# Dealing out the queued matmuls of a transformer block evenly over the attention steps of each tile

### What does this kernel compute?

```python
x = z
x = x + attn_a(ln(x))   # q,k,v = ln(x) @ w(1024x64) @ fc(64x1024) + b; 16 heads of 64; @ fco + b
x = x + ffn(ln(x))      # gelu(ln(x) @ w1(1024x4096) + b1) @ w2(4096x1024) + b2
x = x + attn_b(ln(x))   # qkv = ln(x) @ w_qkv(1024x3072); 16 heads of 64; @ w_proj + b
x = x + ffn(ln(x))      # the same w1, w2
# attention: softmax(q k^T / 8) v over all 2048 keys
```

### Which lines change?

The function `level` puts the queued units into the 64 slots so that each slot gets about the same number of matmuls (COST), in the given order, a part not before its first slot. In the first half a tile's down projection ends after 52 of its 64 units, and the rest, with the third layer norm, moves to the start of the next tile (or into `between`). The "apply" units are interleaved with "proj", "kb" or "down" units. In the second half 22 "down" units in place of 20 are carried over. One "nrm" of each tile moves from its third step to its sixth. The matmuls and the other engines' operations are the same in kind and number.

```diff
--- before.py
+++ after.py
@@ -17,6 +17,7 @@
 KC = 16
 NPAIR = 8
 EPS = 1e-5
+DOWN_A, DOWN_B = 52, 42
 NSLOT = 6
 VW = 192
 
@@ -112,41 +113,76 @@
     return s
 
 
+COST = {"proj": 8, "up": 8, "kb": 8, "vb": 8, "down": 4, "qb": 4, "stat": 16}
+
+
+def level(slots, parts):
+
+    todo = [(lo, un) for lo, units in parts for un in units]
+    cost = [COST.get(un[0], 0) for lo, un in todo]
+    i = 0
+    for g in range(64):
+        share = sum(cost[i:]) / (64 - g)
+
+        done = 0
+        while i < len(todo) and todo[i][0] <= g and (
+                g == 63 or done + cost[i] / 2 <= share or not cost[i]):
+            slots[g].append(todo[i][1])
+            done += cost[i]
+            i += 1
+
+
+def proj_units(u, old=None):
+
+    for e in range(8):
+        if old is not None:
+            yield "apply", 3, old, e
+        yield "proj", u, e
+        yield "prep", 2, u, e
+
+
+def applies_with(u, units):
+
+    units = list(units)
+    for c in range(8):
+        yield from units[c * len(units) // 8:(c + 1) * len(units) // 8]
+        yield "apply", 2, u, c
+
+
 def fill_a(v):
 
     u = v - 1
     s = [[] for _ in range(64)]
+    parts = []
+    if u:
+        parts.append((0, down_units(u - 1, DOWN_A, 64)))
+        parts.append((0, [("stat", 3, u - 1)]))
+        parts.append((3, proj_units(u, u - 1)))
+        parts.append((6, [("stat", 2, u)]))
+        parts.append((6, applies_with(u, kb_units(u - 1))))
+        parts.append((6, (("vb", u - 1, i) for i in range(8))))
+    else:
+        parts.append((3, proj_units(u)))
+        parts.append((10, [("stat", 2, u)]))
+        parts.append((12, (("apply", 2, u, c) for c in range(8))))
+    parts.append((15, (("up", u, i) for i in range(32))))
+    if u == 1:
+        parts.append((15, qb_units(0)))
+    parts.append((15, down_units(u, 0, DOWN_A)))
+    level(s, parts)
     next_q(s, v)
-    if u:
-        spread(s, 0, 4, kb_units(u - 1))
-    spread(s, 4, 8, (("proj", u, e) for e in range(8)))
-    for e in range(8):
-        s[4 + e // 2 + 1].append(("prep", 2, u, e))
-    s[10].append(("stat", 2, u))
-    spread(s, 12, 16, (("apply", 2, u, c) for c in range(8)))
-    if u:
-        spread(s, 9, 15, (("vb", u - 1, i) for i in range(8)))
-    s[18].extend(("up", u, i) for i in range(32))
-    if u == 1:
-        s[18].extend(qb_units(0))
-    spread(s, 19 if u != 1 else 22, 58, down_units(u, 0, 64))
-    s[59].append(("stat", 3, u))
-    spread(s, 60, 64, (("apply", 3, u, c) for c in range(8)))
     return s
 
 
 def between():
+    yield from down_units(2, DOWN_A, 64)
+    yield "stat", 3, 2
+    yield from proj_units(3, 2)
     yield from kb_units(2, 0, 4)
-    for e in range(8):
-        yield "proj", 3, e
-        yield "prep", 2, 3, e
-    yield from kb_units(2, 4, 6)
     yield "stat", 2, 3
-    yield from kb_units(2, 6, 8)
+    yield from applies_with(3, kb_units(2, 4, 8))
     for i in range(4):
         yield "vb", 2, i
-    for c in range(8):
-        yield "apply", 2, 3, c
     for i in range(32):
         yield "up", 3, i
     yield from down_units(3, 0, 64)
@@ -171,16 +207,15 @@
         spread(s, 21, 42, qb_units(2))
         spread(s, 42, 62, qb_units(3))
         return s
-    carry = list(down_units(u - 1, 44, 64)) if u > 4 else []
-    spread(s, 0, 2, carry[:4])
-    spread(s, 2, 10, (("proj", u, e) for e in range(8)))
-    for e in range(8):
-        s[2 + e + 1].append(("prep", 2, u, e))
-    s[11].append(("stat", 2, u))
-    spread(s, 13, 17, (("apply", 2, u, c) for c in range(8)))
-    spread(s, 10, 19, carry[4:])
-    s[20].extend(("up", u, i) for i in range(32))
-    spread(s, 21, 64, down_units(u, 0, 44))
+    parts = []
+    carry = list(down_units(u - 1, DOWN_B, 64)) if u > 4 else []
+    parts.append((0, carry[:8]))
+    parts.append((3 if u > 4 else 2, proj_units(u)))
+    parts.append((8, [("stat", 2, u)]))
+    parts.append((8, applies_with(u, carry[8:])))
+    parts.append((13, (("up", u, i) for i in range(32))))
+    parts.append((13, down_units(u, 0, DOWN_B)))
+    level(s, parts)
     return s
 
 
@@ -189,15 +224,11 @@
     yield "rcp", 63, 0
     yield "rcp", 63, 1
     yield "nrm", 63
-    yield from down_units(6, 44, 52)
-    for e in range(8):
-        yield "proj", u, e
-        yield "prep", 2, u, e
-    yield from down_units(6, 52, 56)
+    yield from down_units(6, DOWN_B, 50)
+    yield from proj_units(u)
+    yield from down_units(6, 50, 56)
     yield "stat", 2, u
-    yield from down_units(6, 56, 64)
-    for c in range(8):
-        yield "apply", 2, u, c
+    yield from applies_with(u, down_units(6, 56, 64))
     for i in range(32):
         yield "up", u, i
     yield from down_units(u, 0, 64)
@@ -212,9 +243,12 @@
             p = 8 * u + g // 8 - 1
             if p >= 0 and p != 31 and g % 8 < 2:
                 yield "rcp", p, g % 8
-            if p >= 0 and p != 31 and g % 8 == 2:
+            first = u > 0 and u != 4 and g // 8 == 1
+            if p >= 0 and p != 31 and g % 8 == 2 and not first:
                 yield "nrm", p
             yield from slots[g]
+            if first and g % 8 == 5:
+                yield "nrm", p
         if u == 3:
             yield "rcp", 31, 0
             yield "rcp", 31, 1
```

### What did one profiled run look like?

How to read it: one execution, slowest core, us unless ns; L and a number is a source line. 1 busy time by engine, 2 the same in 40 slices (tenths; PEclk the granted TensorE clock), 3 DMA queues, 4 the chain that set the end, 5 groups by cost and what they waited for, 6 DMA issues and landing times.

```text
span 2475.3 us, 33082 instructions; the slowest of 8 cores (2469.8 to 2475.3 us)
## 1 busy us (share of the span) xinstructions
PE 2177.9 (88%) x10160; PEld 836.8 (34%) x10160; DVE 994.0 (40%) x1400; ACT 1419.0 (57%) x1564; POOL 209.9 (8%) x361
## 2 busy tenths in 40 slices
PE   3576889998989989998898688889999999999799
PEld 1222224333333333432343222224333433333344
DVE  5677660446413464135503134460345134323410
ACT  2276764765636756575231277774886587568230
POOL 0000000011200012000201311100100010000000
PEclk8699999999999999999999899999999999999999
DMA  8043644684342343322544733314434443443234
GB/s 192 1 86 77 136 95 145 154 176 148 102 145 77 103 155 105 122 92 96 154 145 140 223 111 122 104 65 136 141 128 136 149 143 123 156 142 98 82 125 134
DMA packets 78532, 307.08 MB, mean 124 GB/s; under 512 B 12000, under 2 KB 12128, under 8 KB 76384
## 3 DMA queue, kind: packets, MB, share of 16 engines
q1 hardware_dynamic: 46032, 163.64, 21.2%
q0 software_dynamic: 29072, 132.93, 20.0%
q10 hardware_dynamic: 3264, 8.39, 1.0%
HBM read 296.26 MB, written 59.77 MB: 144 GB/s over the span
## 4 chain that ended last, share of the span: by engine, by line
PE 73%; DVE 10%; issue 8%; ACT 7%; DMA 1%; POOL 0%; DVEq 0%; ACTq 0%; SPq 0%; POOLq 0%
PE F L707 18%; PE F L723 17%; PE S L541 9%; PE PO L556 9%; PE PO L557 7%; ACT PB L739 6%; PE F L658 5%; DVE TMP L928 3%; PE F L669 2%; PE F L684 2%; PE F L694 1%; DVE ST L1026 1%; PE F L586 1%; PE F L580 1%; DVE OC L856 1%
## 5 line engine op out<-in xcount | busy, mean ns | idle before, releaser
L739 ACT ACTIVATE PB<-S,EB 128x1024 bf16<-128x1024 f32 x512 | 536.2, 1112 | 197.2 <-PE S L543 185.0
L739 ACT ACTIVATE PB<-S,EBB 128x1024 bf16<-128x1024 f32 x512 | 537.5, 1111 | 109.1 <-PE S L543 108.6
L723 PE MATMUL F<-HID,WR 128*128 128x512 bf16 x2048 | 485.7, 379 | 2.1 <-ACT HID L819 2.1
L707 PE MATMUL F<-XN,WR 128*128 128x512 bf16 x2048 | 452.5, 383 | 16.8 <-DVE XN L930 11.5
L541 PE MATMUL S<-QT,KB 64*128 64x512 bf16 x1024 | 349.5, 388 | 107.6 <-ACT PB L739 91.4
L556 PE MATMUL PO<-PB,VR 128*128 128x512 bf16 x1024 | 400.1, 391 | 14.5 <-DVE OC L856 9.7
L557 PE MATMUL PO<-PB,VR 128*128 128x512 bf16 x1024 | 395.9, 387 | 0.0
L543 PE MATMUL S<-QT,KB 64*128 64x512 bf16 x1024 | 353.5, 392 | 0.0
L819 ACT ACTIVATE HID<-F,bcols 128x512 bf16<-128x512 f32 x256 | 175.6, 687 | 258.5 <-PE F L707 258.4
L707 PEld LDWEIGHTS F<-XN,WR 128*128 128x128 bf16 x2048 | 201.0, 98 | 266.9 <-issue 31.2
L723 PEld LDWEIGHTS F<-HID,WR 128*128 128x128 bf16 x2048 | 199.4, 98 | 244.5 <-issue 6.3
(11 more groups left out here) (114 smaller groups left out, 1457.2 us busy)
## 6 DMA issues: line engine op xcount, KB each, us to landing
WR<-w_b SPq DMA_DIRECT2D x256, 512.0 KB, 4.0
WR<-wqkv_b SPq DMA_DIRECT2D x48, 512.0 KB, 4.9
VR<-vb_h POOLq DMA_DIRECT2D x32, 768.0 KB, 4.9
w_b<-w POOLq DMA_DIRECT2D x32, 512.0 KB, 6.2
KB<-kb_h POOLq DMA_DIRECT2D x32, 512.0 KB, 4.7
KB<-ka_h POOLq DMA_DIRECT2D x24, 512.0 KB, 5.1
xs_h<-XR POOLq DMA_DIRECT2D x4, 2048.0 KB, 9.3
XR<-xs_h POOLq DMA_DIRECT2D x4, 2048.0 KB, 11.0
```

The lines of the kernel that those rows point to most:

```text
L707: t = pe.matmul(ps[:, :], w[:, o:o + 128], chunk(XN, dc), start=(dc == 0), stop=(dc == 7))
L723: t = pe.matmul(ps[:, :], w[:, o:o + 128], chunk(HID, uc), start=(uc == 0), stop=(uc == 31))
L739: act.activation(PB[:, (s % 4) * 1024:(s % 4) * 1024 + 1024], SB[s % 2][:, :], AF.Exp, bias=(EB if u < 4 else EBB)[:, col:col + 1], scale= ...
```

### What were the times without the change?

| | us |
|---|---|
| median of 3 runs | 2476.54 |
| lowest, highest | 2475.66, 2513.03 |
| the profiled execution: its own time | 2476.37 |
| the profiled execution: its span, slowest core | 2475.3 |
| TensorE busy (88% of the span) | 2177.9 |
| ScalarE busy (57%) | 1419.0 |
| VectorE busy (40%) | 994.0 |
| granted TensorE clock, mean of a core | 0.963 to 0.967 of full speed |

### Faster or slower?

The kernel now needs 12.3% more time.

The changed kernel takes 2785.39 us (median of 4 runs, 2775.31 to 2962.44), the kernel before 2476.59 us in the same comparison. The ratio is 1.1235 with a 95% interval of 1.1197 to 1.1273: about 309 us slower. Experiments are compared by their ratio to the kernel before, because a median can hold disturbed runs and the ratio doesn't.

A forecast was written before the change was run, and what follows sets the result against it. TensorE was taken to bound the kernel, so only its idle time and lowered clock could be gained: 55 us idle plus 5 us clock, less 14 us of new waits, leaves 46 us and 2430 us, between 2402 and 2462.

The forecast's parts named there:

- ScalarE is never waited for: In steps with down units beside attention, ScalarE is 70% busy and TensorE idles only 0.3 us in 100.
- the 14 us that the sum set for all new waits: Cost of GELUs queuing behind two exponentials before freeing banks, and of residuals, reciprocals and applies meeting on VectorE: 14 us.
- 55 us of idle time and 5 us of clock come back, 46 us net: TensorE regains about 30, 9, 10 and 6 us in four stretches, perhaps 5 us of clock, less 14 us of waits.
- the 6 us that were forecast for the work after the last attention step: From 2300 to 2400 us, about 6 of TensorE's 17.4 us idle come back; applies and projection residuals still cost VectorE time.
- the up units came from a slot that was full anyway: Spreading the up projection takes matmuls from an already full slot and gives them to steps without queued matmuls.
- The way to the slower side: TensorE waits 0.3 us for one of two banks in some 380 steps: 114 us, 2530 us in all; slower's chance 0.05.

### Why was the prediction wrong?

The forecast was 2430 us (2402 to 2462), with 0.05 for slower by over 2%; the kernel took 2785.39 us. The main cause is that ScalarE has to load another function table whenever a GELU follows an exponential or an exponential a GELU. With the 32 GELUs of a tile (each follows an "up" unit of 8 matmuls) in one slot there were 16 loads in the whole kernel. With the up units dealt out over 21 to 32 steps of a tile there are 338, each 1283 ns. With the same order and Identity in place of GELU, which needs no load, the kernel took 2434 to 2456 us instead of 2785.39, and the kernel before with the same replacement 2468.78.

**That ScalarE is never waited for (70% busy, 0.3 us of TensorE idle in 100): right for the stretch it was read from, wrong for the steps to come.** This is the step that failed, and with it the 14 us that the sum set for all new waits. The sum had no term for table loads, without a reason given; they cost about 340 us. The 70% were read in steps with exponentials alone and carried over to steps that have a GELU as well. Two exponentials and a GELU, 2 x 1.11 and 0.69 us, are indeed less than the 3.3 us of matmuls in such a step, and the prediction counted nothing else. The trace shows 2.57 us of loads more, a step of 5.43 us and ScalarE busy for 148 of 150 us. About 2.1 us too much in each of 167 steps with up units would make some 350 us (an estimate, a little high, because some of these steps in tiles 2 and 3 have up to 24 matmuls); taking the loads away gave back about 340 us. Less the 8 us that the same replacement gave back in the kernel before, and less the 23 us that the even order is worth without loads, these are the 309 us. The rows for it were there: the profile before had 8 loads of 1283 ns at the GELU's line and 6 at the exponential's, one at each change from one to the other.

The Trainium skill, in "ScalarE: Activation LUTs", section "Table sets: the hidden batching unit", gives the rule: "Batch activation calls by **set**, not by function." The trace agrees: the kernel's Exp, Ln, Square and Identity need no load between them (one load was left in the whole changed kernel with Identity), only GELU does. The same page's section "What ACT_TABLE_LOAD costs" states about 1283 ns for a load and about 1380 ns of draining besides, 2.66 us a switch. The first figure is this trace's to the nanosecond. The second is not seen: the exponentials end at 1903.20, the GELU begins at 1904.51, 1.31 us for the whole switch, and the measurement decides.

**That new waits would cost 14 us, from a GELU queued behind two exponentials and from work meeting on VectorE: the mechanism is there, its size is right, and it isn't what cost the time.** The GELU's place in the queue costs little: with it kept and the loads gone, the kernel takes 0.9875 of the time of the kernel before. On VectorE the meeting is seen in the changed kernel with Identity: from 385 to 1150 us TensorE waits 6.7 and 5.0 us for residual additions, of which none of 0.3 us or more is listed there in the kernel before. Over the whole run these waits come to 24 us, and to 9 us in the kernel before with Identity (core 3 of each).

**That 55 us of idle time and 5 us of clock come back, 46 us net: the right sign for the distribution alone, one and a half times to twice its size.** With Identity on both sides, so without table loads, the dealing out is worth 23 us of 2469 by the ratios and 31 by the lowest run of each. The scores' waits from 385 to 1150 us fell from 20.9 to 5.6 us, as the argument said, but 11.7 us of waits for residuals took most of that back. Of the 6 us that were forecast for the work after the last attention step about 4 came, by the waits and with Identity on both sides: TensorE waits there 7.0 us for the projection's residuals (7.7 before) and 5.1 us for the applies (8.3 before). That work starts some 35 us earlier in the changed order, so stretches with the same times can't be compared there.

**That the up units came from a slot that was full anyway: true for TensorE alone.** For ScalarE that slot was 32 GELUs for one change of table and back. Put back into one slot, with the rest of the change kept, they bring the kernel to 2489.42 us: the other parts, carried down units and interleaved applies, are worth nothing (they lose 0.5%) while the up units don't fill the steps. So the gain and the loss came with the same move.

**The way to the slower side, 0.3 us in some 380 steps and 2530 us,** named the right steps (up units with a GELU behind exponentials) but a wait for the wrong thing. The wait for a bank that it named came to 10.4 us in 17 waits. What there was instead, about 2.1 us for loads, is seven times as much for a step, in 167 steps. That the slower side came true is no merit of this path; the chance of 0.05 followed from its price.

**What a load costs in time.** In steps with one up unit a load cost about 1.0 us of the run: a step took 5.43 us with its two loads of 2.57 us together and 3.24 us without, where ScalarE was idle for 0.53 us. With the up units moved together two at a time there are 142 loads fewer, which at 1.0 us each would be 142 us, and the time fell by 29 us only. Two things took the rest. That order is slower by itself: with Identity on both sides it took 2512.01 us against 2434 to 2456 us, because the steps between have too few matmuls and the scores wait again (131.5 us against 66.2). And each of the loads that are left costs more, 1.25 us by the run without them, because it waits with its GELU for the up unit's matmuls and is then in series with them: in one round ScalarE had been idle for 4.05 us before it. The granted clock averaged 0.87 in a stretch of steps with one up unit, and 1.00 where only down units stand beside the attention. How much of the 309 us is the clock by itself and how much the waiting was not separated; both went when the loads did.

### What carries over to other kernels?

Before spreading work over another engine's steps, list for each engine which function or mode its instruction needs and count the changes in the new order; two kinds of activation interleaved one by one can cost a table load each way, 2.57 us here for a GELU of 0.69 us. Look for the load rows in the profile before: small there, they are the unit price of the new order. Grouping halfway (two at a time) bought almost nothing here: it took matmuls from every second step, which was slower by some 56 to 78 us even with no loads, and the loads that were left stood in series with the matmuls of the up units. Compare whole rounds in the timeline, not counts, and run the new order once without the loads to see what the order alone is worth.

### What did the runs show of the hardware?

A table load took 1283 ns in every one of the 338 cases, and a change of function took 1.31 us from the end of one activation to the start of the next, in the round that was read. The load starts only once the activation behind it may start: in the version with two up units at a time ScalarE was idle for 4.05 us before one, and the load did not use that time. 74 of the 98 loads ahead of a GELU there ended an idle time of ScalarE, 207.5 us in all, that waited for an up unit's matmuls. In the changed kernel TensorE's granted clock was at 1.00 from 2000 to 2100 us, with no up units beside the attention, and averaged 0.77 to 0.97 in the 50 us stretches that lie in the up projections of the tiles. The same 10160 matmuls were busy for 2298.7 us where they had been busy for 2177.9.
